# One activation table for Exp and Ln, the shifted rows' copy ahead of the halo's, a new order of VectorE's pieces, and taps laid out on the host, in a fused edge-filter, state-space mixer and expert kernel

### What is the reference?

```python
gray  = einsum('bchw,c->bhw', x, (0.2989, 0.587, 0.114))
h     = abs(conv3x3(gray, scharr)).sum(channels) / 2          # two 3x3 filters, zero padding
# mixer: 8 heads of 64, state 128; u = layernorm(h)
z, x, B, C, dd_dt, dd_A, trap, angles = split(u @ w_in.T)
A, dt, tr = min(-softplus(dd_A), -1e-4), softplus(dd_dt + dt_bias), sigmoid(trap)
theta = cumsum(tanh(angles) * dt * pi)
alpha, beta, gamma = exp(A*dt), (1-tr)*dt*exp(A*dt), tr*dt
state = alpha*state + B * (x_prev*beta + x*gamma)             # first 32 of B rotated by theta
h    += ((C . state + D*x) * silu(z)) @ w_out.T
h    += shared_mlp(layernorm(h)) + top2_of_8_experts(layernorm(h))   # silu, hidden 1024
```

### What was edited?

- After the second SiLU of an image, ScalarE loads by hand the table set that holds both Exp and Ln (`natural_log_exp_and_others`); the other loads are still placed automatically.
- In `ORDER`, VectorE does `f1` ahead of the second layer norm and `m1` ahead of the gates' sum `pa`; the weight's low half `wv` comes behind `pa`; `split` comes ahead of the third pair; `xi` comes ahead of `th`.
- On the DMA queue the shifted rows (`px`) are sent ahead of the halo (a new piece, `halo`) and of the next image.
- The band matrices come from the host laid out, and only the fp16 split is done on VectorE; the edge taps likewise.
- In the setup, ScalarE's queue starts the weights' loads after the image has landed, half of image 0's halo copies go through that queue, and the weights' high halves are made at the start of the mixer block.

```diff
-        ORDER = ["k0", "m0", "t2", "turn", "dx", "ln2", "uT", "wv", "h0", "n2", "y0", "k1", "grey", "f1", "pa", "m1", "greyv", "sp",
-                 "y1", "k2", "f2", "m2", "split", "pb", "px", "t3", "y2", "k3", "f3", "m3", "pc", "z0", "cg", "lg", "w", "y3", "xg",
-                 "xb", "th", "t1", "sin", "conv", "z1", "bt", "ln1", "xi", "f0", "u"]
-        STAGE = {n: "A" for n in ("grey", "greyv", "split", "conv", "ln1", "u")}
+        ORDER = ["k0", "m0", "t2", "turn", "dx", "ln2", "uT", "h0", "f1", "n2", "y0", "k1", "grey", "m1", "pa", "wv", "greyv", "sp",
+                 "y1", "split", "k2", "f2", "m2", "pb", "px", "halo", "t3", "y2", "k3", "f3", "m3", "pc", "z0", "cg", "lg", "w",
+                 "y3", "xg", "xb", "xi", "th", "t1", "sin", "conv", "z1", "bt", "ln1", "f0", "u"]
+        STAGE = {n: "A" for n in ("grey", "greyv", "split", "halo", "conv", "ln1", "u")}
...
-            program(sp, dict(split=grey, w=w, px=px, t3=t3))
+            program(sp, dict(halo=grey, w=w, px=px, t3=t3))
...
                     A(m["sz"][p][:, mt], R2[:, :], ACT.Silu, scale=inv).then_inc(s_sz, 1)
+                    if mt == 1:
+                        act.preload_act_table_set(SET_EXP_LN)
...
+            act.wait_ge(m["s_wi"], 64)
+            for hi, w32 in m["hi_parts"]:
+                A(hi, w32, ACT.Copy, scale=S_W).then_inc(m["s_hi"], 1)
             program(act, dict(grey=grey, split=split, conv=conv, h0=h0, uT=uT, w=w, pa=pa, pb=pb, pc=pc, px=px, cg=cg, z0=z(0),
...
-            for lo, w32, hi in m["low_parts"]:
+            for n, (lo, w32, hi) in enumerate(m["low_parts"]):
+                dve.wait_ge(m["s_hi"], n + 1)
                 STT(lo, w32, S_W, hi, ALU.mult, ALU.subtract).then_inc(s_lo, 1)
...
         def _(sp):
             load_image(sp, m, x, 0)
-            sp.dma_start(c_a[:, :], consts[:, 0:1024]).then_inc(s_const, 16)
-            sp.dma_start(c_b[:, 0:K_END - 1024], consts[:, 1024:K_END]).then_inc(s_const, 16)
-            sp.wait_ge(s_zero, 2)
-            sp.dma_start(tapb, taps.rearrange("(o n) -> o n", o=1).to_broadcast([P, 18])).then_inc(s_const, 16)
-            for q in range(3):
-                sp.dma_start(etap[32 * q:32 * q + 3, :], edge_taps).then_inc(s_const, 16)
+            sp.dma_start(bandf, band_taps).then_inc(s_taps, 16)
+            sp.dma_start(edgef, edge_taps).then_inc(s_taps, 16)
+            sp.dma_start(c_a[:, 0:K_END], consts).then_inc(s_const, 16)
...
             sp.wait_ge(s_yl, 1)
-            copy_halo(sp, m)
+            copy_halo(sp, m, (0,))
             load_image(sp, m, x, 1)
...
         def _(act):
+            act.wait_ge(s_x, 16)
             for i, (a, b) in enumerate(parts):
-                act.dma_start(wstage[i][:, 0:b - a], w_in[:, a:b]).then_inc(s_wi, 16)
-            act.dma_start(wstage_o, w_out).then_inc(s_wi, 16)
-
-            act.wait_ge(s_x, 16)
+                act.dma_start(wstage[i][:, 0:b - a], w_in[:, a:b]).then_inc(m["s_wi"], 16)
+            act.dma_start(wstage_o, w_out).then_inc(m["s_wi"], 16)
...
-            act.wait_ge(s_wi, 64)
-            for i, (a, b) in enumerate(parts):
-                nc.scalar.activation(wi_flat[0][:, a:b], wstage[i][:, 0:b - a], ACT.Copy, scale=S_W).then_inc(s_hi, 1)
-            nc.scalar.activation(wo_flat[0], wstage_o, ACT.Copy, scale=S_W).then_inc(s_hi, 1)
+            act.wait_ge(s_yl, 1)
+            copy_halo(act, m, (1,))
...
-            for ch in range(2):
-                for dx in range(3):
-                    for dy in range(3):
-                        tap = tapb[:, ch * 9 + dy * 3 + dx:ch * 9 + dy * 3 + dx + 1]
-                        shift = c_a[:, K_S + dy * P:K_S + (dy + 1) * P]
-                        if dy == 0:
-                            nc.vector.tensor_scalar(bandf[:, ch, dx, :], shift, tap, None, ALU.mult).then_inc(s_band, 1)
-                        else:
-                            dve.wait_ge(s_band, n)
-                            nc.vector.scalar_tensor_tensor(bandf[:, ch, dx, :], shift, tap, bandf[:, ch, dx, :],
-                                                           ALU.mult, ALU.add).then_inc(s_band, 1)
+            dve.wait_ge(s_taps, 32)
+            nc.vector.tensor_scalar(band[0], bandf, S_T, None, ALU.mult).then_inc(s_band, 1)
+            nc.vector.tensor_scalar(edge[0:96], edgef[0:96], S_T, None, ALU.mult).then_inc(s_edge, 1)
+            dve.wait_ge(s_band, 1)
+            nc.vector.scalar_tensor_tensor(band[1], bandf, S_T, band[0], ALU.mult, ALU.subtract).then_inc(s_band, 1)
```

More of the change, by code:

```diff
@@ L45 @@
 WI = C_M + NM
-K_ID, K_UP, K_UNI, K_S, K_IO, K_TI, K_PH, K_TOK, K_END = 0, 128, 384, 512, 896, 904, 1032, 1160, 1192
+K_ID, K_UP, K_UNI, K_IO, K_TI, K_PH, K_TOK, K_END = 0, 128, 384, 512, 520, 648, 776, 808
 GRAY = (0.2989, 0.587, 0.114)
@@ L56 @@
 EPS = 1e-5
+SET_EXP_LN = "natural_log_exp_and_others"
 LO_AT = 32
@@ L82, in take, with build @@
         raise MemoryError(f"no room for {cols * 2} bytes: {[x[0].shape[1] - x[1] for x in self.areas]}")
-def build(nc, x, consts, taps, edge_taps, w_in, w_out, bias_row, d_row, w_gate, w_ffn, slot_init, out):
+def build(nc, x, consts, band_taps, edge_taps, w_in, w_out, bias_row, d_row, w_gate, w_ffn, slot_init, out):
     root = ExitStack()
@@ L115, in build @@
             "image_in", "halo_in", "grey_red", "grey_green", "grey_done", "grey_hi", "grey_lo")]
-        m["s_lo"] = root.enter_context(nc.semaphore("mixer_weights_lo"))
+        m["s_wi"], m["s_hi"], m["s_lo"] = (root.enter_context(nc.semaphore(n)) for n in (
+            "mixer_weights_in", "mixer_weights_hi", "mixer_weights_lo"))
         m["s_xtile"] = [root.enter_context(nc.semaphore(f"x_tile_in{r}")) for r in range(2)]
-        setup_block(nc, m, x, consts, taps, edge_taps, w_in, w_out, bias_row, d_row, w_gate)
+        setup_block(nc, m, x, consts, band_taps, edge_taps, w_in, w_out, bias_row, d_row, w_gate)
         mixer_block(nc, m, x, w_ffn)
@@ L145, in mixer_memory @@
     m["d_row"] = a.take(NH, F32)
-    m["edge_taps_hi"] = a.take(4, F16)
     m["zero"] = a.take(W, F32)
@@ L181, in mixer_memory, with setup_block @@
     m["cumc"] = [small(NH) for _ in range(2)]
-def setup_block(nc, m, x, consts, taps, edge_taps, w_in, w_out, bias_row, d_row, w_gate):
+def setup_block(nc, m, x, consts, band_taps, edge_taps, w_in, w_out, bias_row, d_row, w_gate):
     with ExitStack() as ctx:
         sem = lambda n: ctx.enter_context(nc.semaphore(n))
-        s_const, s_wi, s_hi, s_zero = (sem(n) for n in (
-            "consts_in", "weights_in", "weights_hi", "zeros_and_consts_built"))
+        s_const, s_taps, s_zero = sem("consts_in"), sem("taps_in"), sem("zeros_and_consts_built")
         s_x, s_halo, s_g0, s_g1, s_grey, s_yh, s_yl = m["grey_sems"]
@@ L194, in setup_block @@
         c_a = flat(m["bt"][0])
-        c_b = flat(m["ct"][0])
         wstage = [flat(m["xs"][0]), flat(m["xs"][1]), flat(m["xin"][0])]
         wstage_o = flat(m["sz"][0])
[L198 to L201, removed]
+        bandf = flat(m["og"])[:, 0:6 * P]
+        edgef = flat(m["sz"][1])[:, 0:4 * P]
+        band = [b.rearrange("p c d n -> p (c d n)") for b in m["band"]]
+        edge = m["edge_band"].rearrange("p m c n -> p (m c n)")
         zero = m["zero"]
@@ L227, in _ @@
         def _(act):
+            act.wait_ge(s_x, 16)
             for i, (a, b) in enumerate(parts):
-                act.dma_start(wstage[i][:, 0:b - a], w_in[:, a:b]).then_inc(s_wi, 16)
-            act.dma_start(wstage_o, w_out).then_inc(s_wi, 16)
-            act.wait_ge(s_x, 16)
+                act.dma_start(wstage[i][:, 0:b - a], w_in[:, a:b]).then_inc(m["s_wi"], 16)
+            act.dma_start(wstage_o, w_out).then_inc(m["s_wi"], 16)
             nc.scalar.activation(m["greyf"], m["ximg"][:, 0], ACT.Copy, scale=GRAY[0]).then_inc(s_g0, 1)
             act.wait_ge(s_grey, 1)
-            act.wait_ge(s_zero, 4)
+            act.wait_ge(s_zero, 3)
             nc.scalar.activation(m["grey"][0][:, :, 1:W + 1], m["greyf"], ACT.Copy, scale=S_G).then_inc(s_yh, 1)
-            act.wait_ge(s_wi, 64)
-            for i, (a, b) in enumerate(parts):
-                nc.scalar.activation(wi_flat[0][:, a:b], wstage[i][:, 0:b - a], ACT.Copy, scale=S_W).then_inc(s_hi, 1)
-            nc.scalar.activation(wo_flat[0], wstage_o, ACT.Copy, scale=S_W).then_inc(s_hi, 1)
+            act.wait_ge(s_yl, 1)
+            copy_halo(act, m, (1,))
         @block.vector
@@ L244, in _ @@
             nc.vector.memset(zero, 0.0).then_inc(s_zero, 1)
-            nc.vector.memset(flat(m["sz"][1])[:, 32:36], 0.0).then_inc(s_zero, 1)
             for t in (*m["grey"], m["halo"]):
@@ L260, in _ @@
                 ALU.subtract).then_inc(s_yl, 1)
-            dve.wait_ge(s_const, 144)
+            dve.wait_ge(s_taps, 32)
[3 more added lines that the diff above has]
+            nc.vector.scalar_tensor_tensor(band[1], bandf, S_T, band[0], ALU.mult, ALU.subtract).then_inc(s_band, 1)
+            dve.wait_ge(s_edge, 1)
```

(47 more changed lines are left out.)

### Where does the old version spend its time?

The page is one execution under the profiler, slowest core; times in us unless marked ns, Lnnn a source line. Parts: engine busy times, 40 slices in busy tenths (PEclk is TensorE's granted clock), DMA queues, the critical chain, the costliest instruction groups (busy, mean ns, idle before and its releaser), DMA issues.

```text
span 1231.7 us, 29051 instructions
## 1 busy us (share of the span) xinstructions
PE 1137.7 (92%) x9822; PEld 970.5 (79%) x9823; DVE 773.8 (63%) x1483; ACT 711.7 (58%) x1320; POOL 507.4 (41%) x531
## 2 busy tenths in 40 slices
PE   2699999999999999997789999999999999999998
PEld 1477777777777777776678998899998999998997
DVE  6578898989989898887377553333433343433332
ACT  2567766767767776665257754445554445544443
POOL 0233434444434444443007772344554445544421
PEclk9889999999999999998589999999999999999999
DMA  5112022222222111222116532133322233222335
GB/s 177 44 44 76 25 74 79 77 77 60 77 77 77 57 53 61 78 69 69 56 48 206 197 123 69 36 50 51 51 44 46 47 51 51 47 45 46 58 44 171
DMA packets 61987, 88.97 MB, mean 72 GB/s; under 512 B 8882, under 2 KB 52578, under 8 KB 61874
## 3 DMA queue, kind: packets, MB, share of 16 engines
q1 hardware_dynamic: 44290, 65.64, 17.1%
q0 software_dynamic: 17072, 20.61, 10.5%
q10 hardware_dynamic: 576, 2.09, 0.5%
HBM read 56.41 MB, written 26.88 MB: 68 GB/s over the span
## 4 chain that ended last, share of the span: by engine, by line
PE 48%; DVE 2%; ACT 1%; issue 0%; DVEq 0%
PE bank L329 15%; PE bank L331 15%; PE bank L330 15%; PE bank L1557 2%; ACT scratch L1404 0%; DVE scratch L1449 0%; DVE scratch L1464 0%; ACT scratch L1409 0%; DVE scratch L1456 0%; ACT L1404 0%; ACT scratch L1399 0%; DVE ffn_hi L1158 0%; DVE ffn_hi L1181 0%; DVE ffn_hi L1116 0%; DVE ffn_hi L1119 0%
## 5 line engine op out<-in xcount | busy, mean ns | idle before, releaser
L1404 ACT ACTIVATE scratch<-bank 128x512 f32<-128x512 f32 x220 | 130.8, 595 | 261.1 <-PE bank L331 243.6
L331 PE MATMUL bank<-scratch,ffn_lo 128*128 128x256 f16 x1008 | 277.3, 275 | 0.0
L1456 DVE SCALAR_TENSOR_TENSOR scratch<-scratch 128x512 f16<-128x512 f32 x220 | 152.1, 695 | 173.8 <-ACT scratch L1409 173.8
L329 PE MATMUL bank<-scratch,ffn_hi 128*128 128x256 f16 x880 | 241.7, 275 | 4.4 <-DVE scratch L1449 4.4
L329 PE MATMUL bank<-ffn_hi,scratch 128*128 (+1 forms) x880 | 241.1, 274 | 4.5 <-DVE scratch L1464 4.5
L330 PE MATMUL bank<-scratch,ffn_hi 128*128 128x256 f16 x880 | 241.6, 274 | 0.0
L331 PE MATMUL bank<-ffn_hi,scratch 128*128 (+1 forms) x880 | 241.1, 274 | 0.0
L330 PE MATMUL bank<-ffn_lo,scratch 128*128 (+1 forms) x880 | 241.1, 274 | 0.0
L1365 POOL DMA_INDIRECT h_sum<-scratch x78 | 125.6, 1610 | 207.1 <-DVE scratch L1471 195.2
L329 PE MATMUL bank<-scratch 128*128 128x256 f16 (+3 forms) x512 | 145.3, 297 | 30.8 <-PEq L186 24.2
L331 PE MATMUL bank<-scratch 128*128 128x256 f16 (+3 forms) x512 | 146.2, 296 | 0.0
(11 more groups left out here) (222 smaller groups left out, 2457.1 us busy)
## 6 DMA issues: line engine op xcount, KB each, us to landing
scratch<-in_x SPq DMA_DIRECT2D x16, 768.0 KB, 5.8
scratch<-in_w_ffn SPq DMA_DIRECT2D x16, 640.0 KB, 5.7
ffn_lo<-in_w_ffn SPq DMA_DIRECT2D x16, 512.0 KB, 3.7
h_sum<-scratch SPq DMA_DIRECT2D x29, 256.0 KB, 3.3
ffn_hi<-ffn_hi SPq DMA_DIRECT2D x16, 448.0 KB, 6.3
x_rows<-scratch SPq DMA_DIRECT2D x16, 256.0 KB, 4.3
scratch<-x_rows SPq DMA_DIRECT2D x16, 256.0 KB
scratch<-h_sum SPq DMA_DIRECT2D x16, 256.0 KB, 3.0
```

What stands on the lines that cost most here:

```text
L329: pe.matmul(out, a[0], b[0], start=start, stop=False, skip_group_check=True)
L331: return pe.matmul(out, a[1], b[0], start=False, stop=stop, skip_group_check=True)
L1404: A(hs[n % 2], H[n][:, :], ACT.Silu, scale=inv1).then_inc(s_silu, 1)
L1456: STT(hT[r][1][:, c, :], hs[n % 2].rearrange("p (c t) -> p c t", c=2), S_FH, hT[r][0][:, c, :], ALU.mult, ALU.subtract).then_inc(s_hl, 1)
```

### How fast was the old version?

| | |
|---|---|
| time, median of 3 (lowest to highest) | 1233.96 us (1233.64 to 1296.59) |
| profiled execution: time, span | 1233.73 us, 1231.7 us |
| busy: TensorE, VectorE, ScalarE, GpSimd | 1137.7, 773.8, 711.7, 507.4 us |
| first matrix product | 24.24 us |
| mixer stage | from 24 us to about 610 us |
| expert stage | from about 610 us to the end |

### What was predicted before the run?

The mixer was taken as bound by TensorE and VectorE, both nearly full and alternating as critical. 0.7 us an image over some 17 images (12 us) plus 4 us setup gave 1218 us; 1214 us was taken, range 1198 to 1227.

### Did it help?

The kernel now needs 2.3% less time.

The changed kernel takes 1203.2 us (median of 4 runs, 1200.5 to 1208.2) against 1233.8 us before: 30.6 us less, a ratio of 0.977 (95% interval 0.974 to 0.979). The profiled execution took 1203.1 us, its span is 1201.1 us.

What follows compares the result with a forecast made beforehand.

Steps and rivals of the forecast that it cites:

- refilled waits: Whole kernel: counted stalls called a lower bound on what refilled waits give back, so 1214 us taken instead of 1218.
- setup: Before the mixer: 9 us of VectorE tap arithmetic go, weights' low halves end near 25 instead of 28.7 us; 4 us.
- rows' copy and addition: Mixer: shifted rows leave 5 us earlier, scaling ends near 224 us, addition fills a VectorE wait; 0.5 us an image.
- table and order: Mixer: mask wait vanishes, masked-product wait halves, much given back by pieces ahead of the third pair; 0.2 us an image.
- The addition into VectorE's wait: Mixer: the 1.23 us addition fills VectorE's 1.36 us wait; 0.5 us counted, since VectorE then waits for the layer norm's root.
- The table: ScalarE, each image: two of four table loads go, one for Tanh comes, one moves; VectorE's 0.82 us mask wait vanishes.
- TensorE's wait for masked products: Mixer: the 1.09 us wait shrinks by about half, as the gates' sum moves behind the masked products.
- The rival: Mixer: late scaled rows hold VectorE 2 us longer an image, halo holds the convolution; about 1262 us; slower chance 0.04.

### Why the time fell, and what the prediction had wrong

The kernel went from 1233.8 to 1203.2 us, 2.3% less. The prediction gave 1214 us with 1198 to 1227 us, and a chance of 0.33 for faster by over 2%, against 0.63 for a change within 2%; its sum was 16 us. The direction is right and most waits were named rightly, but one term of the sum is far too small. The measured time lies in the range because the range was wide: what was added up reaches 1218 us only, and the 4 us more that were taken off for refilled waits came from no row.

**The main cause.** At full clock an image of the mixer takes 32.35 us instead of 33.8 us (each the mean of two alternating lengths), because VectorE and TensorE, both busy for over 90% of it, wait less for each other, for ScalarE and for GpSimd, and because two operations that lengthened each other no longer overlap. Of 30.6 us less in the span, 22.8 lie in the fifteen periods of images, 5.4 ahead of the first image's sine. Three steps, each a kernel that ran, lead from one period to the other:

| kernel | mean period at full clock | step |
|---|---|---|
| before | 33.8 us | |
| new order of VectorE's pieces alone | 33.2 us | 0.6 us |
| all of the change but the rows' part (the rows' copy behind the halo's, the addition in its old place) | 32.8 us | 0.4 us, with the table and the setup |
| the changed kernel | 32.35 us | 0.5 us, with the addition in VectorE's wait |

Of the whole time, four parts, each made alone on the kernel before, took 0.84% (rows' copy ahead and the addition moved), 0.80% (order of VectorE's pieces), 0.40% (setup) and 0.34% (table). Their sum, 2.38%, is that of the whole, 2.34%, but not because the parts add up. Setup, order and table add up to 1.54% alone, and together they gave 2.08%; the rows' part gave 0.84% alone, and only 0.26% behind these three (each ratio is known to 0.2 or 0.3%). The parts help each other in one place and share a gain in another.

| term | predicted | measured alone |
|---|---|---|
| setup | 4 us | 5 us |
| rows' copy and addition | 8.5 us (0.5 x 17) | 10 us |
| table and order | 3.4 us (the rest of 0.7 x 17) | 4 + 10 us |

**Setup: right, and a little low.** It was said that the weights' low halves would end at about 25 instead of 28.7 us. They ended at 22.2 us (17.58 + 4.62). With the setup alone changed the kernel took 1229.4 us, a ratio of 0.996.

**The addition into VectorE's wait: right, and rightly sized.** It was said that the scaled rows would be ready near 224 us, so that the 1.2 us addition would fill the 1.36 us wait for the rotation's rounding, for 0.5 us net, as VectorE would wait for the layer norm's root behind it. In the changed kernel the scaling ends before the addition starts and the wait is gone at full clock. The addition moved on top of the rows' copy gives 7.4 us (ratio 0.992 against 0.998), against 8.5 us. What took the rest of its 1.2 us is the root, as said (5.7 to 9.4 us of waiting in all), and the mask of the first pair of heads, which was not said: a wait of 0.39 us an image, which the kernel with all but the rows' part doesn't have.

**The step that failed: table and order, counted as 0.2 us an image.** It was said that the new order gives back most of what it gains, since the weight's low half and the image's split come to stand ahead of the third pair. The giving back is real: with the split alone moved the kernel took the same time (ratio 0.999), and TensorE's wait for masked products (scores times decay, made by VectorE) rose from 10.4 to 16.0 us in all. But the whole order alone took 0.80%, 10 us or 0.6 us an image, and the table 4 us alone. What was left out of the sum is in these two lines, the rotation of B and C on VectorE (L801) and the scaling of the shifted rows on GpSimd (L639) in the kernel before; durations are least, median and most in ns.

```profile
L801 DVE TENSOR_TENSOR ffn_lo<-ffn_hi,scratch x32: 1212/1539/2090, 56.0 to 570.4; 128x1024 f32<-128x1024 f32 x32
L639 POOL TENSOR_TENSOR ffn_hi<-ffn_hi,ffn_lo x32: 1037/1508/2024, 57.4 to 564.2; 128x512 f32<-128x512 f32 x32
```

After the change the same operations show:

```profile
L773 DVE TENSOR_TENSOR ffn_lo<-ffn_hi,scratch x32: 1217/1222/1227, 50.6 to 542.3; 128x1024 f32<-128x1024 f32 x32
L611 POOL TENSOR_TENSOR ffn_hi<-ffn_hi,ffn_lo x32: 1036/1042/1487, 44.9 to 536.0; 128x512 f32<-128x512 f32 x32
```

In one period of the kernel before, its timeline has the rotation as below, and the scaling beside it from 228.52 us for 3.33 us:

```profile
227.74 3.21 DVE L801 TENSOR_TENSOR ffn_lo<-ffn_hi,scratch 128x1024 f32<-128x1024 f32 x2
```

The rotation took 3.21 us where it takes 2.36 us alone. Behind it TensorE waited for the edge sum (the absolute values of the two filters' outputs, added by VectorE), 7.9 us in all. With only the rows' copy moved ahead, the period at full clock fell from 33.5 and 34.1 us to 33.0 and 33.6 us; with the copy ahead but the scaling held until it overlapped again, it went back to 33.5 and 34.1 us. So the overlap costs 0.5 us an image. Two parts of the change remove it, each by itself: the rows' copy ahead, and the early split, which lets the halo's and the rows' copies start sooner. The prediction counted it for neither. It is also why the rows' part adds less at the end: in the kernel with all but the rows' part, the scaling ended where the rotation began, and what putting the rows' part back gave was in the main the addition's place (0.26% by the ratios; 5.7 us between two executions at the same mean clock of 0.973).

What stays open is how the order's 10 us are made up. The order alone took TensorE's wait for the edge sum from 7.9 to 0.5 us, while its wait for masked products rose from 10.4 to 14.2 us. But the early split alone took the overlap away too and gained nothing, so the overlap's end pays there only together with the other moves (masked products ahead of the gates' sum, the common part of the scores ahead of the second norm, the weight's low half later). These moves were not run without the split.

The Trainium skill (SBUF — State Buffer, "SBUF: two separate sides") says that a VectorE operation with two SBUF inputs and a GpSimd operation that reads SBUF exclude each other on a shared pair of ports, and that the later one waits for the whole of the other. The trace agrees: a rotation of 1.22 us alone takes up to 2.09 us, a scaling of 1.04 us up to 2.02 us, and what is added, 0.87 and 0.98 us, is most of the other operation.

**The table: the wait was right, but it is not the whole of it.** It was said that VectorE pays for the loads only by the 0.82 us wait for the mask, and that it vanishes. With the table alone it did vanish, for 4 us (ratio 0.997), since waits for scores and for the rounding rose in its place. Taken out of the changed kernel, the table costs 6.6 us, and VectorE's wait for masks is 6.3 us longer (11.0 against 4.7 us; what is left is the 0.39 us at the first pair). The Trainium skill (ScalarE: Activation LUTs, "Table sets: the hidden batching unit") names the set that holds both exp and ln. The trace agrees: neither Ln nor the Exp after it has a load ahead any more, and Tanh has got one of 1.28 us, which hides behind VectorE's work.

**TensorE's wait for masked products: said to halve, and it hardly fell.** It was said that the 1.09 us wait at the second pair would shrink by about half. It is gone there, and one of 0.78 us stands at the third pair; in all the wait is 9.1 us after the change and 10.4 us before.

**The rival did not come.** The prediction's way to a slower kernel was that the rows come too late for the addition, or the halo for the convolution, at 1262 us. GpSimd waited for the rows' transfer twice in sixteen images, 2.1 us in all, where it had waited 100.9 us before, and no wait of the convolution for its halo stands in TensorE's list.

### What carries over to other kernels?

When a loop's engines hand the critical role to each other, look for elementwise operations on VectorE and GpSimd that lie side by side and whose longest run is well above their shortest (2.09 against 1.21 us here). Parting the two was worth 0.5 us an image here, as much as the wait that the transfer was moved for. Count such a shared gain once, and find it by taking each part out of the changed kernel as well as adding it alone. A piece moved earlier may pay only beside other moves: the early split alone was worth nothing, and the order that holds it 10 us.

### What was not expected?

Two operations that overlap on these engines both show the longer time: 1.22 to 2.06 us on VectorE and 1.04 to 2.00 us on GpSimd, when the overlap is forced in every image. The rest of the surprise is the clock: at 0.95 an image takes 1.3 to 1.9 us more, and among runs of one kernel 0.01 of mean granted clock goes with 4 to 10 us of total time (1224.2 us at 0.979 and 1237.3 us at 0.964 in the kernel with only the rows' copy ahead). That is as much as a whole part of this change, and parts of 4 us can't be read from one run.
